# Expert stages of a two-layer gated attention and mixture-of-experts kernel: two TensorE signals a step, products of four steps, score on the down product

## The edit

TensorE's pass k is now hT(k-1), T(k+2), then signal A (`e_a`), then gu(k+1), down(k-2), then signal B (`e_b`): two signals, and products of the steps k-1, k+2, k+1 and k-2. x_out's result, silu's and the hidden values get a second buffer each; T's result alternates between two PSUM banks in stage 0. VectorE's h is one product of 128x352 (silu x up) and gives its signal at once; the score is worked out after it and has a signal `e_w` and four buffers. y_out moves from ScalarE to VectorE and multiplies down's result by the score (128x512). The register loads of a step's experts are done once and kept, not twice. `expert_pace` waits for A at every third DMA, for B at the next, and for nothing at the third. SyncE waits for A where it waited for e_t.

```diff
@@ pool: expert_pace
-                o, i = c * SS, 1 + n // 3
-                events = ((e_gu, o + i + 2), (e_t, o + i + 3), (e_ht, o + i + 2))
-                pool.wait_ge(*events[n % 3])
+                k = 1 + n // 3
+                if n % 3 == 0:
+                    pool.wait_ge(e_a, a_sig(c, k))
+                elif n % 3 == 1:
+                    pool.wait_ge(e_b, b_sig(c, k))
@@ act: experts
+                for k in range(-2, SS + 1):
+                    if c and k + 2 < SS:
+                        x_out(k + 2)
+                    if 0 <= k - 1:
+                        hT_out(k - 1)
+                    if not c and k + 2 < SS:
+                        x_out(k + 2)
+                    if 0 <= k + 1 < SS:
+                        silu(k + 1)
@@ dve: experts
+                    v.tensor_tensor(EH[u], ESI[u][:, :, 1:1 + EI], gu[:, :, 1 + EI:1 + 2 * EI], ALU.mult).then_inc(e_h, 1)
                     S.step(v.tensor_scalar(q, gu[:, :, 0], 1e-20, None, ALU.add))
                     S.step(v.reciprocal(q, q))
-                    S.step(v.scalar_tensor_tensor(w, ESI[:, :, 0], 0.5e-20, q, ALU.add, ALU.mult))
-                    for t in range(G):
-                        ins = v.scalar_tensor_tensor(EH[:, t, :], ESI[:, t, 1:1 + EI], w[:, t:t + 1],
-                                                     gu[:, t, 1 + EI:1 + 2 * EI], ALU.mult, ALU.mult)
-                    ins.then_inc(e_h, 1)
+                    if o + i >= 4:
+                        dve.wait_ge(e_ye, o + i - 3)
+                    v.scalar_tensor_tensor(w, ESI[u][:, :, 0], 0.5e-20, q, ALU.add, ALU.mult).then_inc(e_w, 1)
+
+                def y_out(i):
+                    u = i % 2
+                    dve.wait_ge(e_b, b_sig(c, i + 2))
+                    dve.wait_ge(e_w, o + i + 1)
+                    if o + i >= 2:
+                        dve.wait_ge(e_st[u], 8 * (o + i - u))
+                    v.tensor_tensor(YB[u][:, :, :], t3(bank(6)), EW[:, i % 4, :].unsqueeze(2).to_broadcast([P, G, D]),
+                                    ALU.mult).then_inc(e_ye, 1)
...
+                for k in range(-1, SS + 2):
+                    if 0 <= k - 2:
+                        y_out(k - 2)
+                    if k + 1 < SS:
+                        h(k + 1)
+                    if c:
+                        n = k - 1
+                        if 0 <= n < 3 * TC and n % 3 == 1:
+                            add_rows(start + n // 3, n // 3 % 4)
+                        if 0 <= n < 3 * TC and n % 3 == 2:
+                            add_to_x(start + n // 3, start)
+                        early(k)
@@ pe: experts (waits of the products; then the order)
+ T(i):    e_ld; e_te >= o + i (stage 1), i - 1 (stage 0)
+ gu(i):   e_te >= o + i + 1; e_w >= o + i - 1
+ hT(i):   e_h >= o + i + 1; e_hte >= o + i
+ down(i): e_hte >= o + i + 1; e_ye >= o + i
+                for k in range(-2, SS + 2):
+                    if k <= SS:
+                        if 0 <= k - 1:
+                            ins = hT(k - 1)
+                        if k + 2 < SS:
+                            ins = T(k + 2)
+                        ins.then_inc(e_a, 1)
+                    if k + 2 < SS:
+                        experts_of[k + 2] = slot_experts(pe, c, k + 2)
+                    if -1 <= k:
+                        if k + 1 < SS:
+                            ins = gu(k + 1, experts_of[k + 1])
+                        if 0 <= k - 2:
+                            ins = down(k - 2, experts_of.pop(k - 2))
+                        ins.then_inc(e_b, 1)
```

More of the change, by code:

```diff
@@ L235, in build @@
         e_ld = [sem(f"ex_load{i}") for i in range(4)]
-        e_t, e_te, e_gu, e_si, e_h, e_ht, e_hte, e_y, e_ye = (sem("ex_" + n) for n in (
-            "xT", "xT_out", "gu", "silu", "h", "hT", "hT_out", "y", "y_out"))
+        e_a, e_b, e_te, e_si, e_h, e_w, e_hte, e_ye = (sem("ex_" + n) for n in (
+            "xT_hT", "gu_y", "xT_out", "silu", "h", "score", "hT_out", "y_out"))
         e_st = [sem(f"ex_store{i}") for i in range(2)]
@@ L256, in build, with xT_bank, a_sig, b_sig @@
         gu_bank = [PS[:, 1 + 2 * u:3 + 2 * u, :].rearrange("p a (c n) -> p (a c) n", c=2) for u in range(2)]
+        hT_bank = PS[0:EI, 5, :].rearrange("p (t n) -> p t n", t=G)
+        def xT_bank(c, i):
+            return 7 if c == 0 and i % 2 else 0
+        def a_sig(c, k):
+            return c * SIG + k + 3
+        def b_sig(c, k):
+            return c * SIG + k + 2
         def chunk_tiles(c):
@@ L1136, in y_out @@
[L1136 to L1161, removed]
@@ L1162, in experts @@
-                for i in range(3 if c else 3 + (SS - 8), SS - 2):
-                    body(i, i % 4)
-                    if c:
[L1165 to L1171, removed]
+                    act.wait_ge(e_a, a_sig(c, i - 2))
+                    if i >= 2:
+                        act.wait_ge(e_b, b_sig(c, i - 3))
+                    elif c:
+                        act.wait_ge(e_b, SIG)
@@ new lines, in x_out, with silu, hT_out @@
+                    nc.scalar.activation(EXT[i % 2], bank(xT_bank(c, i)), ACT.Copy).then_inc(e_te, 1)
+                def silu(i):
+                    act.wait_ge(e_b, b_sig(c, i - 1))
+                    if o + i >= 2:
+                        act.wait_ge(e_w, o + i - 1)
+                    nc.scalar.activation(ESI[i % 2], gu_bank[i % 2][:, :, 0:1 + EI], ACT.Silu).then_inc(e_si, 1)
+                def hT_out(i):
+                    act.wait_ge(e_a, a_sig(c, i + 1))
+                    if i >= 2:
+                        act.wait_ge(e_b, b_sig(c, i))
+                    nc.scalar.activation(EHT[i % 2].rearrange("p (t n) -> p t n", t=G), hT_bank,
+                                         ACT.Copy).then_inc(e_hte, 1)
@@ L1589, in experts @@
                     start = (c - 1) * TC
-                    for i in range(SS - 1):
-                        body(i, i % 4)
-                        if i % 3 == 1:
-                            add_rows(start + i // 3, i // 3 % 4)
-                        if i % 3 == 2:
-                            add_to_x(start + i // 3, start)
-                        early(i)
-                    add_to_x(start + TC - 1, start)
-                else:
-                    def four(q):
-                        for r in range(4):
-                            body(q * 4 + r, r)
-                    S.loop(0, SS // 4 - 1, four, 3 * 4)
-                    for i in range(SS - 4, SS - 1):
-                        body(i, i % 4)
+                for k in range(-1, SS + 2):
[9 more added lines that the diff above has]
+                            add_to_x(start + n // 3, start)
+                        early(k)
             dve.wait_ge(ld_first, 32)
@@ L1838, in hT @@
                 def hT(i):
-                    pe.wait_ge(e_h, o + i + 2)
-                    if not isinstance(i, int) or i + o >= 1:
+                    pe.wait_ge(e_h, o + i + 1)
+                    if o + i:
                         pe.wait_ge(e_hte, o + i)
                     for t in range(G):
-                        ins = nc.tensor.transpose(PS[0:EI, 5, t * P:(t + 1) * P], EH[:, t, :], ID)
-                    ins.then_inc(e_ht, 1)
-                def down(i, u, e):
+                        ins = nc.tensor.transpose(hT_bank[:, t, :], EH[i % 2][:, t, :], ID)
```

102 lines of the change are left out of this document (44 added, 58 removed).

## The program it belongs to

```python
rw = _route(x, gate_w, gate_bias)          # sigmoid scores, 8 of 64 experts for a token, normed
def _mlp(x, gw, uw, dw):
    return jax.nn.silu(x @ gw.T) * (x @ uw.T) @ dw.T      # 128 -> 88 -> 128
routed = jnp.einsum('eth,te->th', expert_out, rw)
```

## Baseline

| | |
|---|---|
| median of 3 timed runs | 1222.67 us (1218.69 to 1224.83) |
| span of the profiled execution | 1362.7 us; no time of its own beside the span is given for it |
| span minus median | 140.0 us |
| PE, DVE, ACT, POOL busy | 84%, 62%, 50%, 40% |
| expert stage 0, first to last T/gu/hT/down | 582 to 807 us |
| expert stage 1 | 812 to 1047 us |
| closing stage | 1047 to 1363 us |

### One profiled run, no edit

One profiled execution on the slowest core, in us unless ns is written; L12 is line 12 of the kernel. 1 busy time (PEld: TensorE's weight loads), 2 busy tenths in 40 slices (PEclk: granted clock), 3 DMA queues, 4 the chain that ended last, 5 costly groups with the idle time before them and its releaser, 6 DMA issues.

```text
span 1362.7 us, 20951 instructions
## 1 busy us (share of the span) xinstructions
PE 1146.9 (84%) x6232; PEld 780.7 (57%) x6232; DVE 844.2 (62%) x2982; ACT 678.3 (50%) x1192; POOL 538.7 (40%) x544
## 2 busy tenths in 40 slices
PE   5999989758888878777878866798788889889998
PEld 3656656435555546466767856787776444344443
DVE  5888876976666657853333223456656568777753
ACT  3556654425454534334444442445445566566776
POOL 0000000326666630436666626555551767773000
PEclk8999999869999999879898887989888999999999
DMA  9997000001111130044555543545445335542342
GB/s 264 299 281 265 0 0 1 1 7 42 43 44 45 42 95 16 1 129 155 172 164 170 178 138 115 153 155 164 149 139 191 108 133 181 182 144 74 128 175 97
DMA packets 104391, 164.89 MB, mean 121 GB/s; under 512 B 13423, under 2 KB 63063, under 8 KB 99673
## 3 DMA queue, kind: packets, MB, share of 16 engines
q1 hardware_dynamic: 87806, 130.39, 29.5%
q0 software_dynamic: 16512, 33.59, 8.2%
HBM read 94.46 MB, written 69.47 MB: 120 GB/s over the span
## 4 chain that ended last, share of the span: by engine, by line
PE 59%; DVE 16%; another core or an unknown queue 8%; ACT 6%; issue 6%; DMA 2%; POOL 2%; SPq 0%; ACTq 0%; DVEq 0%
PE PS L1834 6%; PE PS L705 5%; PE PS L695 5%; PE PS L1666 5%; PE PS L1851 5%; PE PS L1676 4%; PE PS L1640 4%; PE PS L1659 4%; PE PS L1645 3%; PE PS L1828 3%; PE PS L1843 2%; PE PS L1721 2%; DMA sb_RW<-in_ctx 2%; DVE sb_A L1571 2%
## 5 line engine op out<-in xcount | busy, mean ns | idle before, releaser
L963 POOL DMA_INDIRECT sb_Y<-sorted_out,sb_POS x256 | 258.3, 1009 | 190.7 <-issue 63.6
L944 POOL DMA_INDIRECT sorted_rows<-sb_XR,sb_POS x256 | 246.0, 961 | 158.1 <-issue 62.5
L1834 PE MATMUL PS<-sb_WGU,sb_A 128*128 x768 | 153.9, 349 | 27.9 <-issue 17.8
L1567 DVE TENSOR_SCALAR sb_A<-PS 128x4 f32<-128x4 f32 x96 | 15.5, 162 | 240.1 <-ACT sb_A L1130 127.0
L1834 PEld LDWEIGHTS PS<-sb_WGU,sb_A 128*128 128x128 f32 x768 | 132.1, 212 | 38.0 <-issue 38.0
L705 PE MATMUL PS<-sb_A,sb_RT 128*128 128x512 f32 x256 | 133.9, 607 | 18.4 <-DVE sb_A L528 9.9
L1851 PE MATMUL PS<-sb_RW,sb_A 88*128 x768 | 118.1, 301 | 28.2 <-ACT sb_A L1140 14.5
L904 POOL TENSOR_TENSOR sb_A<-sb_A 88x512 f32<-88x512 f32 x16 | 21.2, 1344 | 299.6 <-ACT sb_A L1083 299.6
L1125 ACT ACTIVATE sb_A<-PS 128x512 f32<-128x512 f32 x96 | 57.2, 596 | 153.8 <-PE PS L1828 84.5
L1851 PEld LDWEIGHTS PS<-sb_RW,sb_A 88*128 88x128 f32 x768 | 103.9, 210 | 42.5 <-issue 41.9
L528 DVE SCALAR_TENSOR_TENSOR sb_A<-sb_A,sb_RW 128x512 f32<-128x512 f32 x124 | 85.1, 689 | 65.6 <-ACT sb_A L377 52.9
(11 more groups left out here) (274 smaller groups left out, 2097.0 us busy)
## 6 DMA issues: line engine op xcount, KB each, us to landing
sb_RW<-routing SPq DMA_DIRECT2D x31, 1024.0 KB
sorted_rows<-sb_RT SPq DMA_DIRECT2D x2, 12288.0 KB, 80.3
sb_A<-sorted_rows SPq DMA_DIRECT2D x96, 256.0 KB
sorted_out<-sb_A SPq DMA_DIRECT2D x96, 256.0 KB
sb_WGU<-in_wgu SPq DMA_DIRECT2D x1, 5664.0 KB, 60.6
sorted_rows<-sb_XR,sb_POS POOLq DMA_INDIRECT x256
sb_Y<-sorted_out,sb_POS POOLq DMA_INDIRECT x256
sb_RW<-in_wd SPq DMA_DIRECT2D x1, 2816.0 KB
```

The source lines that it names most:

```text
L944: pool.indirect_dma_start(out=xs[c], in_=XR[:, t, :], in_offset=None, out_offset=bass.IndirectOffsetOnAxis(ap=POS[:, b * TOPK + k:b * TOPK ...
L963: pool.indirect_dma_start(out=GBUF[r][:, k * D:(k + 1) * D], out_offset=None, in_=ys[c], in_offset=bass.IndirectOffsetOnAxis(ap=POS[:, b * ...
L1834: ins = mm(gu_bank[r % 2][:, t, 0:1 + 2 * EI], EXT[:, t * P:(t + 1) * P], WGU[:, e[t], :], start=True, stop=True)
```

## Expected

TensorE's queue, waiting for signals late while GpSimd issues indirect DMAs, was taken as the bound. Shorter steps gave 36.5 + 35.3 = 72 us profiled, times 0.27 = 19.5: 1222.67 - 19.5 = 1203 us, range 1166 to 1232.

## Measured

Change in run time: -0.5%.

| | median, us | runs | ratio to before, 95% interval |
|---|---|---|---|
| kernel after | 1218.72 (1210.38 to 1222.86) | 20 | 0.995 (0.9932 to 0.9968) |
| kernel before, beside it | 1223.71 (1215.44 to 1228.97) | 20 | |

5 us were gained; 19.5 were forecast. The time lies near the rival "nothing to gain in timed runs" (1216.6 to 1223). It is inside the range too, but that range (1166 to 1232) holds both kernels.

What follows compares the result with a forecast made beforehand.

Steps and rivals of the forecast that it cites:

- nothing to gain in timed runs: Rival: in timed runs expert steps are already near 3.1 us, only stage ends are left; 1216.6 to 1223 us, chance 0.22.
- Late signals on top of GpSimd's DMAs: Expert stages: TensorE's signals come late while GpSimd issues indirect DMAs, costing 1.68 us a step in stage 0, 1.60 in stage 1.
- the free step: Step at 792.59 us, behind the last scatter: TensorE's four products stand end to end in 2.97 us, slack 0.22 us.
- what they lack must be idle time: Timed runs took 140 us less than the profiled one; end-to-end stretches can't shrink, so all of it is idle time.
- the share of the delay that timed runs have: Part of the profiled delay left in timed runs: 0.21 if idle time shrinks in proportion, 0.90 if everything does; 0.27 taken.
- Two signals: 0 us: TensorE sends two signals a step, not four: 0 us gained; by the skill's 26 ns each, an estimated 5 us.
- Distances: Longer distance between a TensorE signal and its use: tightest slack grows from 0.22 to 1.17 us, the others about 1.5.
- Pace: Expert steps: three indirect DMAs at 1.26 us hold a stage 0 step to 3.78 us; 3.75 taken for stage 1.
- VectorE: y_out and h's wider product add 0.27 us a step, 13 us in stage 1, beside TensorE if y_out comes within 1.17.
- Ends of the stages: Order one pass deeper, but the drain's work follows as before: 0 us, bounds -3 and +3 us a stage.
- Delay in full: Rival: timed runs have the delay as the profiled one does; 72 x 0.90 = 65 us gained, 1158 us, chance 0.14.
- longer runs of DMAs: Rival: GpSimd issues without a break, signals come later, 4.9 us a step; 1229 to 1245 us; slower outcomes together 0.16.

## Looking back

### Why the prediction was wrong

**What bounds the kernel.** It was read off the one execution that was not like the others. Eleven profiles were taken after it, of before, after and eight variants, one of them twice; their spans are 1195.6 to 1240.5 us, each within 1.1% of its timed median. Late signals on top of GpSimd's DMAs were a true reading of the earlier trace rows, and false of the kernel. (That those of ScalarE and VectorE are on time was read off the free step, where TensorE's are too.) By the same cuts as above, the first profile of before beside the second:

| us | to gu(0) | gu(0) to gu(47) | restart | gu(48) to gu(95) | drain | closing |
|---|---|---|---|---|---|---|
| first profile | 584.2 | 214.6 | 14.8 | 222.7 | 10.3 | 316.1 |
| second | 555.6 | 147.1 | 34.6 | 183.3 | 8.4 | 290.4 |

Each stretch in which GpSimd issued is longer in the first (ahead of gu(0) it issues in attention 1); only the restart is shorter, since TensorE had taken 67.5 us longer to come to it. What slowed that execution isn't known.

Nor was all of the excess idle time, as "what they lack must be idle time" had it. TensorE's busy time is 1146.9 us in the first profile and 1095.3 in the second, 51.6 of the 143 us; in gu(0) to gu(47) it is 172.8 and 145.4, at a granted clock of 0.90 and 0.97. Where the clock is low a product takes longer (the eight matmuls of a down 2.07 us in place of 1.06), so fewer waits also made busy stretches shorter.

**The step that failed** is the share of the delay that timed runs have: "The floor makes the first far likelier; I take 0.27". The text had named it as the step most likely to fail. By the second profile it is 0. The term "42 x (4.65 - 3.78) + 43 x (4.57 - 3.75)", 72 us and 19.5 with that share, measures 42 x (3.04 - 2.97) + 42 x (3.89 - 3.81), 6 us, and the 2.9 of stage 0 go into the wait for the scatter. The bound of 0.21 came from the assumption that the 140 us "are missing there in proportion" in steps, attention 1 and closing stage. The table shows another sharing: the parts ahead of gu(0) and the closing stage lost more than they were said to hold (28.6 and 25.7 us, where 26 and 13 were counted), the steps of stage 0 lost all but 0.07 of their 1.68 us, and the restart, which the sum didn't have, took 19.8 back. What was held against the rival, that "26 + 13 us of like idle time elsewhere must then stay whole", left out that a stage made shorter can run into another wait.

A second error sits under it. "2.97 us is TensorE's own work, and 1.68 us of a step in stage 0 and 1.60 in stage 1 are something else" is right of stage 0 only. In stage 1 TensorE also does layer 1's early products: in the undisturbed profile a step is 3.89 us, and TensorE is busy for 3.59 of them (150.64 / 42). So of the 0.92 us above 2.97 there, 0.30 is waiting that a change of order could take. The earlier trace rows had it already: 166.67 us busy in 43 steps are 3.88 a step. The 3.75 us taken for the step after are near the 3.81 measured; it is the 4.57 that they were taken from which does not hold.

**Two signals: 0 us.** Right; two more cost nothing that shows. The experiment with them is at 0.9958 beside 0.995, and its stages are as long to 0.2 us in the sum. By the estimate of 5 us from the Trainium skill (TensorE: Matmul & The Clock Gate, "The cost: per-tile semaphore tail"), made for signals that lie on the path, it would be at 0.999. The trace does not agree with such a cost here.

**Distances.** Right: slack of y_out 1.19 us (1.17 said), of gu 1.70 and of hT 1.65 (about 1.5 each); y_out 0.69, h's product 0.51 (0.54 said).

**Pace.** The 3.78 us were said to be a floor for the step of stage 0. They are not: a step takes 2.97 us and GpSimd falls behind, which the text allowed for in the next sentence ("unless GpSimd falls behind") and then set aside. The 161 us of scatter were right, and they end the stage in both kernels. That stage 1 then begins hardly earlier (2.3 us, counted from gu(0)) stood among the signs of being wrong, as did y_out before down taking over.

**VectorE.** "It lies beside TensorE as long as y_out comes within 1.17 us." In stage 0 it does. In stage 1 and its drain it doesn't: 3.4 us of waits in the steps, 2.0 us in the drain. The mechanism was named, its size not taken into the sum.

**Ends of the stages: 0, bounds 3 us a stage.** The sum of stage 1 is within the bounds (1.1 us shorter), but only because large parts cancel: the fills of the two stages are 3.8 and 4.7 us shorter, the last two steps of stage 1 2.1 shorter, its drain 5.7 longer. Of the 4.8 us that the change gains in the profile, the 42 steady steps of stage 1 give 3.2; the rest is ends against ends. "In the drain silu, h, hT, hT_out, down, y_out follow one another as before" left out the fourth down and the work ahead of y_out.

**The rivals.** "Nothing to gain in timed runs" came true in stage 0 (3.04 us a step, near the 3.1 said), and so did its second ground (GpSimd's queue), which costs 2 to 3 us of gain only; a step of stage 1 takes 3.89 us. "Delay in full" and "longer runs of DMAs" have nothing to stand on without the delay.

### What to carry to other kernels

When a profiled execution is 11% longer than the timed runs, profile again before reading any wait off it; where that can't be done, give the waits of the slow profile no share in the timed runs. Two profiles of a 0.5% change are also only as good as their clocks: compare the granted clock of each stretch, and where the profiled run stands among the timed ones. A change that deepens a pipeline is worth its slack only in stages that wait: look for the queue that ends the stage (here 128 DMAs of 1.26 us) and price fill and drain on their own, for they can outweigh the steady steps. A burst of small work on an engine that every step waits for can cost as much as the order of the steps: cutting it in two was worth as much as the whole change, and came on top of it.

### What the runs showed of the hardware

- Indirect DMAs that GpSimd issues back to back stand 1.26 us apart, 0.96 busy and 0.30 idle, in all twelve profiles: 128 scatters took 161.0 us from first start to last in before, after and each variant with all of them. In the first profile, where they waited for late signals, they took 194.8.
- One execution of the twelve shown or told of here was 11% longer, with signals of TensorE up to 8.1 us late while GpSimd issued; in the others, with the same DMAs 1.26 us apart, none is more than 0.03 us late.
- The granted clock of an execution differs within one kernel, from 0.941 to 0.956 in twelve runs of before, and the time with it, from 1227.6 to 1213.2 us.
- The granted clock is 0.57 in the restart of after, which holds 27 us of idle TensorE, and 0.65 in its drain, where single products alternate with waits. These are means of two levels, 2.4 GHz (1.00) and 1.2 (0.50). The eight matmuls of a down take 2.07 us in that drain and 1.05 to 1.15 in the steps.
